# A two-layer graph kernel: the order in which alpha is made, rounded and split on three engines

**Profiler page.** One profiled execution on the slowest core, in us unless ns is written; L12 is line 12 of the kernel. 1 busy time (PEld: TensorE's weight loads), 2 busy tenths in 40 slices (PEclk: granted clock), 3 DMA queues, 4 the chain that ended last, 5 costly groups with the idle time before them and its releaser, 6 DMA issues.

```text
span 658.9 us, 12246 instructions
## 1 busy us (share of the span) xinstructions
PE 620.0 (94%) x4084; PEld 571.0 (87%) x4084; DVE 536.7 (81%) x1446; ACT 333.1 (51%) x681; POOL 307.8 (47%) x423
## 2 busy tenths in 40 slices
PE   8989989898998989989899998999989899898995
PEld 6978988897998989988899888989989899898984
DVE  5787797887888878798787978879888787987876
ACT  4644545373454635545455453644546355454544
POOL 1571381635618155281644716356181552816422
PEclk9999999999998999999899898999989999899998
DMA  8511223333033330433313233231333303232001
GB/s 282 213 33 45 69 96 112 128 110 118 16 116 125 113 129 12 126 105 113 129 61 92 89 112 129 72 116 55 113 128 113 129 9 126 76 112 65 33 1 64
DMA packets 31952, 64.00 MB, mean 97 GB/s; under 512 B 3983, under 2 KB 13202, under 8 KB 31890
## 3 DMA queue, kind: packets, MB, share of 16 engines
q1 hardware_dynamic: 31196, 62.44, 28.5%
q10 hardware_dynamic: 694, 0.79, 0.3%
HBM read 47.45 MB, written 15.76 MB: 96 GB/s over the span
## 4 chain that ended last, share of the span: by engine, by line
PE 51%; POOL 17%; issue 15%; DVE 14%; ACT 2%; DMA 1%; POOLq 0%; DVEq 0%
PE bank L389 16%; PE bank L375 14%; POOL alpha_lo L1292 11%; PE bank L492 4%; PE bank L488 4%; PE bank L487 4%; DVE stats L946 4%; POOL alpha_hi L1211 3%; DVE y_h L932 2%; PE bank L436 2%; PE bank L433 2%; PE bank L432 2%; DVE x L961 2%; POOL rstd L1233 2%; ACT shared L647 1%
## 5 line engine op out<-in xcount | busy, mean ns | idle before, releaser
L389 PE MATMUL bank<-y_hi,alpha_hi 128*128 128x256 f32 (+1 forms) x512 | 153.7, 300 | 26.7 <-POOL alpha_lo L1292 19.0
L389 PE MATMUL bank<-y_hi,alpha_lo 128*128 128x256 f32 (+1 forms) x512 | 151.1, 295 | 0.0
L389 PE MATMUL bank<-y_lo,alpha_hi 128*128 128x256 f32 x512 | 150.4, 294 | 0.0
L389 PEld LDWEIGHTS bank<-y_hi,alpha_hi 128*128 128x128 f32 x512 | 104.1, 203 | 32.8 <-issue 21.2
L1230 POOL TENSOR_SCALAR var<-mv 128x2 f32<-128x2 f32 x64 | 13.9, 217 | 235.8 <-DVE mv L952 198.5
L1292 POOL TENSOR_TENSOR alpha_lo<-alpha,alpha_hi 128x512 fp32r<-128x512 f32 x60 | 77.8, 1296 | 74.0 <-ACT alpha_hi L698 71.5
L389 PEld LDWEIGHTS bank<-y_hi,alpha_lo 128*128 128x128 f32 x512 | 104.1, 203 | 0.6
L389 PEld LDWEIGHTS bank<-y_lo,alpha_hi 128*128 128x128 f32 x512 | 104.2, 203 | 0.0
L660 ACT ACTIVATE y_hi<-y_h 128x256 fp32r<-128x256 f32 x64 | 26.5, 414 | 132.8 <-DVE y_h L911 132.7
L375 PE MATMUL bank<-w_hi,xt_lo 128*128 128x258 f32 (+1 forms) x232 | 78.2, 337 | 0.0
L375 PE MATMUL bank<-w_lo,xt_hi 128*128 128x258 f32 (+1 forms) x232 | 78.1, 337 | 0.0
(11 more groups left out here) (133 smaller groups left out, 1691.2 us busy)
## 6 DMA issues: line engine op xcount, KB each, us to landing
adj_sb<-in_adj_t_dram SPq DMA_DIRECT2D x64, 256.0 KB, 3.5
x_sb<-in_x_dram SPq DMA_DIRECT2D x16, 512.0 KB, 5.6
out_dram<-shared SPq DMA_DIRECT2D x15, 512.0 KB, 4.3
xt<-in_x_t_dram SPq DMA_DIRECT2D x14, 512.0 KB, 4.4
x_blocks_moved<-y_h SPq DMA_DIRECT2D x56, 128.0 KB, 2.2
shared<-x_blocks_moved SPq DMA_DIRECT2D x14, 512.0 KB, 3.4
si_row<-si_line SPq DMA_DIRECT2D x15, 256.0 KB, 3.5
xt<-in_x_t_dram SPq DMA_DIRECT2D x4, 256.0 KB, 5.4
```

The source lines that it names most:

```text
L389: last = pe.matmul(dst[:, 0:y.shape[-1]], a[:, j, nodes(t)], y[:, j, :], start=(j == 0 and n == 0), stop=(j == T - 1 and n == 2))
```

**Timings so far.**

| what | value |
|---|---|
| median of three runs | 664.83 us |
| the profiled execution's own time | 660.86 us |
| its span | 658.9 us |
| TensorE matmul busy | 620.0 us (94%) |
| VectorE busy | 536.7 us (81%) |
| ScalarE busy | 333.1 us (51%) |
| GpSimd busy | 307.8 us (47%) |
| granted TensorE clock, 120 to 161 us | 1.00 |
| granted TensorE clock, 161 to 201.5 us | 0.96 |
| one step (second x1 power to the next step's) | 194.44 to 234.90 us |

**Computes.**

```python
# layer 0
Xw = X @ Wv + bv
sj = Xw @ aw[:d, 0]
si = Xw @ aw[d:, 0]
e = jax.nn.leaky_relu(sj[:, None, :] + si[:, :, None] + ab[0], negative_slope=0.2)
alpha_matrix = A * jnp.exp(e)
transition = alpha_matrix / (jnp.sum(alpha_matrix, axis=-1, keepdims=True) + 1e-12)
for k in range(3):
    H = H + Xk @ Wk[k] + bk[k]
    Xk = jnp.einsum('bij,bjd->bid', transition, Xk)
x = layernorm(x + relu(H))
# layer 1
weight = adj * jnp.exp(query @ key^T)
weight = weight / jnp.sum(weight, axis=2, keepdims=True)
x = layernorm(x + weight @ value)
```

**Patch.** On ScalarE a regular step runs its third exponential ahead of the first rounding, and the fourth ahead of the second. The step before the first regular one (`second_step`) runs all four exponentials first, and of its four tiles ScalarE then rounds only the last, GpSimd the first three. On VectorE two of the products with adj go between the sums of layer 0 (`layer0_end`), the third goes behind them ahead of x1's norm, and the fourth stays behind the norm. On GpSimd the low part of tile 1 goes ahead of the second power of layer 0. Three smaller edits change the order of y1's splits against x1's low parts in the first regular step, and of one split against a product in the last but one.

```diff
@@ -769,14 +769,14 @@
                 leaky(at, 1)
                 exp_alpha(at, 1)
                 round_y1(at, 3)
-                round_alpha(at, 0)
-                xw_tile(at, 0)
                 leaky(at, 2)
                 exp_alpha(at, 2)
-                round_alpha(at, 1)
-                xw_tile(at, 1)
                 leaky(at, 3)
                 exp_alpha(at, 3)
+                xw_tile(at, 0)
+                wait(act, alpha_hi_ready, at.tile(2, 2))
+                round_alpha(at, 3)
+                xw_tile(at, 1)
                 xw_tile(at, 2)
                 xw_tile(at, 3)
 
@@ -787,12 +787,8 @@
                     second_step(at)
                 elif at.live(1):
                     round_y1(at, 0)
-                    if at.is_step(0):
-                        round_y1(at, 1)
-                        round_x1t(at, 0)
-                    else:
-                        round_x1t(at, 0)
-                        round_y1(at, 1)
+                    round_x1t(at, 0)
+                    round_y1(at, 1)
                     round_y1(at, 2)
                     round_y1(at, 3)
                     g_tiles(at)
@@ -806,12 +802,12 @@
                         exp_alpha(at, 0)
                         leaky(at, 1)
                         exp_alpha(at, 1)
-                        round_alpha(at, 0)
                         leaky(at, 2)
                         exp_alpha(at, 2)
-                        round_alpha(at, 1)
+                        round_alpha(at, 0)
                         leaky(at, 3)
                         exp_alpha(at, 3)
+                        round_alpha(at, 1)
                         for t in range(T):
                             xw_tile(at, t)
                     else:
@@ -1014,14 +1010,9 @@
                 y1_tile(at, 0)
                 y1_tile(at, 1)
                 y1_split(at, 0)
-                if at.is_step(0):
-                    y1_tile(at, 2)
-                    y1_split(at, 1)
-                    x1t_lows(at, 0)
-                else:
-                    x1t_lows(at, 0)
-                    y1_tile(at, 2)
-                    y1_split(at, 1)
+                x1t_lows(at, 0)
+                y1_tile(at, 2)
+                y1_split(at, 1)
                 y1_tile(at, 3)
                 y1_split(at, 2)
                 y1_split(at, 3)
@@ -1035,19 +1026,23 @@
                 p_mul(at, 3)
                 p_split(at, 2)
 
-            def layer0_end(at, fill=None):
+            def layer0_end(at):
                 h_sum(at, 0)
                 residual0(at, 0)
-                if fill is not None:
-                    fill()
+                if at.live(2):
+                    p_split(at, 3)
                 h_sum(at, 1)
                 stat0(at, 0)
                 residual0(at, 1)
                 mean_var0(at, 0)
+                if at.live(2):
+                    a_mul(at, 0)
                 h_sum(at, 2)
                 stat0(at, 1)
                 residual0(at, 2)
                 mean_var0(at, 1)
+                if at.live(2):
+                    a_mul(at, 1)
                 h_sum(at, 3)
                 stat0(at, 2)
                 residual0(at, 3)
@@ -1104,19 +1099,19 @@
                 a_mul(at, 0)
                 y1_tile(at, 3)
                 y1_split(at, 2)
+                a_mul(at, 1)
                 y1_split(at, 3)
-                a_mul(at, 1)
-                y2_lo_tile(at, 0)
                 a_mul(at, 2)
-                y2_lo_tile(at, 1)
                 h_sum(at, 0)
                 residual0(at, 0)
+                a_mul(at, 3)
                 h_sum(at, 1)
                 stat0(at, 0)
                 residual0(at, 1)
                 mean_var0(at, 0)
-                a_mul(at, 3)
+                y2_lo_tile(at, 0)
                 stat0(at, 1)
+                y2_lo_tile(at, 1)
                 h_sum(at, 2)
                 mean_var0(at, 1)
                 residual0(at, 2)
@@ -1139,9 +1134,9 @@
                     u0_tile(at, t)
                 turn_si(at)
                 p_first_half(at)
-                layer0_end(at, lambda: p_split(at, 3))
+                layer0_end(at)
+                a_mul(at, 2)
                 if at.x1_by_dma(1):
-                    a_mul(at, 0)
                     norm0(at, 0)
                     norm0(at, 1)
                     turn_x1(at, 0)
@@ -1150,8 +1145,7 @@
                     norm0(at, 3)
                     turn_x1(at, 2)
                     turn_x1(at, 3)
-                for t in range(1, T):
-                    a_mul(at, t)
+                a_mul(at, 3)
                 for t in range(T):
                     y2_lo_tile(at, t)
                 layer1_end(at)
@@ -1173,8 +1167,8 @@
                     p_mul(at, 0)
                     norm0(at, 2)
                     norm0(at, 3)
+                    p_split(at, 0)
                     p_mul(at, 1)
-                    p_split(at, 0)
                     p_mul(at, 2)
                     p_split(at, 1)
                     p_mul(at, 3)
@@ -1283,7 +1277,7 @@
 
             def alpha_split(at, t):
                 a_hi, a_lo = alpha_hi[:, at.slot(2), t, :], alpha_lo[:, at.slot(2), t, :]
-                if t >= ACT_ROUNDED:
+                if t != T - 1 if at.is_step(-1) else t >= ACT_ROUNDED:
                     wait(pool, alpha_ready, at.tile(2, t))
                     wait(pool, ty1_done, at.done(0))
                     pool.sem_inc(passed, 1)
@@ -1338,10 +1332,11 @@
                     layer0_scale(at, 0)
                     if at.live(2):
                         alpha_split(at, 0)
+                        alpha_split(at, 1)
                     layer0_scale(at, 1)
                     if at.live(2):
-                        for t in range(1, T):
-                            alpha_split(at, t)
+                        alpha_split(at, 2)
+                        alpha_split(at, 3)
 
             steps(step, -2)
 
```

**Estimate beforehand.** TensorE, busy for 94% of the span, was taken as the bound. Gains of 10 x 3.8 + 4 x 2.1 = 46 us, less 14 x 0.5 = 7 us, gave about 40 us less: 625 us, from 610 to 648 us.

**After the run.** The kernel now needs 5.7% less time.

The changed kernel takes 625.14 us (median of 4 runs, 624.94 to 625.33), against 663.25 us (median of 4, 660.66 to 664.87) for the kernel before in the same comparison. The ratio is 0.943, with a 95% interval from 0.939 to 0.947. The spans of the two profiled executions are 658.9 and 623.0 us, so 35.9 us are to be found in the traces.

The account below looks back on a forecast made before the run.

Parts of the forecast that it names:

- What bounds a step: At the layer-0 product of powers (L389), TensorE waits up to 1.3 us for alpha's last low part, in 15 steps.
- What the gap cost: At L389, wait plus slower matmuls behind it: 3.8 us per step late, about 2.1 us in first steps, 46 us together.
- What the change adds: On the path to x1, 1.2 us of products and a 1.3 us low part; taken as 0.5 us per step, 7 us.
- The margin of the low parts: On GpSimd, alpha's fourth low part was to come near 199.6 us, ahead of TensorE's 200.6.
- The way to the other side: Before L432, late x1 makes a new, longer gap with slow clock: about 675 us; chance of over 1% slower 0.04.

**Why the prediction was right, and which term was not.**

**What bounds a step: right.** The prediction took as the loss TensorE's idle time in ty2 (the product of alpha by y2, L389) ahead of alpha's last low part (what rounding leaves of alpha, made on GpSimd), and a half clock behind it. The main cause of the 38 us gained (663.25 to 625.14) is that this gap is gone: two products of alpha by adj now run between VectorE's layer-0 sums, so GpSimd has the low parts in time, and TensorE's wait for them fell from 19.0 us to 0.4 us. With VectorE's part of the change alone the kernel took 615.8 us; with ScalarE's alone it took 660.7 us, against 661.5 us before.

**What the gap cost: right in size, wrong in where.** The prediction had 3.8 us a step late in the run and 2.1 us in the first steps, where the clock held, 46 us in all. Against a step without these waits (36.7 us, measured with the rest of the change in place and GpSimd's order put back) a step of before at 40.46 us lost 3.75 us and one at 39.1 us lost 2.4 us. But the steps where the clock held were not only the first: two stand at 75 to 154 us, one at 275 to 314 us and one near 436 to 475 us, all with gaps of 0.4 to 0.5 and 1.3 us. There were 4 of them and 9 with the slow clock, so the sum is 4 x 2.4 + 9 x 3.75 = 43 us. A small part of the difference is a reading: the prediction had the next product start at 210.17 us, and it started at 210.00 us. That the clock falls because of the gap is shown by filling it: 11 extra matmuls in the gap of the kernel before, with the wait ending where it did, brought 661.5 us to 647.0 us, all 13 steps to 38.9 to 39.3 us and the matmuls behind it from 0.22 to 0.12 us apart. So of the 43 us in these steps about 14 were the clock's and about 29 the waits' own. Why the clock held in 4 of the 13 steps stays open. The Trainium skill, page "TensorE: Matmul & The Clock Gate", section Part 1, says that the throttled state is the default and that activity releases it; the trace agrees, since the same matmuls ran 0.12 instead of 0.22 us apart when more work stood ahead of them.

**What the change adds: mis-sized, and the reason was another.** The prediction allowed 0.5 us a step because the turned x1 (the output of layer 0), which comes back by a trip through DRAM, was to arrive about when TensorE wants it for g, the product behind ty2. A step lost 0.73 us (37.42 against 36.69 us on average), 9.5 us in 13 steps, and 43 - 9.5 = 34 us is what the two traces show there. Two things had been priced at nothing.

The first is the length of x1's norms on VectorE. The norm of two tiles takes 1.71 and 2.19 us beside GpSimd's low parts, where it took 0.73 us, and with GpSimd's order put back 0.73 and 1.78 us. VectorE, busy for 91% of the span, then comes later to y1's first tile (198.05 us). The part of the change that puts a low part ahead of the second power (GpSimd's part of x1's norm) made the kernel slower by 11 us: undone, it took 614.1 us. The power itself ended 4.8 us ahead of ty2's start (188.42 against 193.26 us), where it had ended 5.4 us ahead (195.14 against 200.57 us), but VectorE did not wait for it.

The second is the rounding of the turned x1 on ScalarE, which stands between its arrival and g. x1 arrived as forecast, 5.4 us behind ty2's start (about 198.7 against 193.26 us; forecast 3.4 to 5.4 us), but ScalarE rounds it only behind y1's late first tile (198.57 us), at 198.90 us, and g starts at 199.65 us after a wait of 0.5 us. In none of the 13 steps was ScalarE idle between these two roundings, so VectorE set the time, and not the DMA. The DMA was close behind, though: x1 landed 0.1 to 0.9 us ahead of its rounding, 0.2 us in the step read here. An estimate from these numbers: a VectorE that came earlier to y1 with x1 still landing at 198.7 us would have saved 0.2 of the 0.5 us in this step.

**The margin of the low parts: missed, without harm.** The last low part was forecast near 199.6 us, 1.0 us ahead of ty2's start (200.6). GpSimd starts it 0.4 us ahead of ty2 (192.83 against 193.26 us) and has it done 0.9 us behind that start (194.13 us), and TensorE still doesn't wait, because it wants that tile at 194.33 us. The slow norms, 2.4 us more than at their old length, stand ahead of the fourth product of alpha by adj on VectorE.

**The way to the other side:** the prediction named a late x1, with a new and longer gap at g and the slow clock behind it. A new gap did come at g's first matmul, but it is 0.5 us long and the clock stays at 1.00 there.

**The number: closer than the working.** The forecast of 625 us met the median, 625.14 us. That closeness is chance: the gain was put 3 us too high and the price 2.5 us too low, about 39 us in all where the two traces differ by 35.9 us, of which the 13 steps gave 34.0 us and the start and end the rest. The 625 us were counted from 664.83 us, and the runs of before spread from 660.66 to 664.87 us, which is more than the agreement. Of such runs one of 664.4 us had a mean granted clock of 0.969 and one of 656.3 us 0.979.

**What to carry to other kernels.**

Count a wait of TensorE together with what its clock does behind it: a gap of 1.3 us cost 1.5 us more in matmuls at half clock in 9 of 13 steps, and in this kernel even useless matmuls in the gap paid. To get an operand early, find the instruction that is ready but stands late in an in-order queue (here two products behind a block of sums), move that one alone, and time each engine's part of a change by itself: of the three parts here ScalarE's gave nothing alone, and GpSimd's cost 11 us. Before GpSimd work is moved beside VectorE work, look in the trace for what that VectorE instruction takes beside a busy GpSimd.

**What the runs showed of the hardware.**

The length of a VectorE instruction depends on GpSimd. The norm of two 128x256 tiles (a tensor_scalar from and to SBUF) took 0.73 us alone, and 1.71 to 2.19 us beside low parts on GpSimd. The same instruction is not always longer beside a low part: a product of alpha by adj took 0.69 us at 185.49 us after the change, and 1.17 us at 187.50 us with GpSimd's order put back, both with a low part on GpSimd. GpSimd was slower too where they met: the two low parts beside the norm took 3.09 us, where one beside nothing took 1.3 us. The Trainium skill, page "SBUF — State Buffer", section "Who interferes with whom", says that a VectorE instruction in a two-port mode, which tensor_scalar can enter, shares a pair of ports with GpSimd, and that the later of the two is blocked for the other's whole instruction. No row here shows the mode; the trace agrees in direction, since the first pair's norm ran its 1.71 us while two low parts ran on GpSimd, and 0.73 us where none did.

In one execution of the kernel before, a gap of 1.3 us in TensorE's work brought the half clock in 9 steps of 13 and not in 4, and with the gap filled in none. After the change the four runs lie within 0.4 us of each other, where those of before lie within 4.2 us.
